# Feed-forward of a hybrid transformer: one-hots in two pieces, no drain ahead of the weighing, the last expert's score as three f16 columns, and the third part of h made by ScalarE

### What is the reference?

```python
def _L0_ffn_ref(hidden_states, Wq, keys, down_embed, up_embed, Wg, Wu, Wd):
    HEADS, NUM_EXPERTS, NUM_KEYS, TOPK = 4, 2048, 128, 8
    q = hidden_states @ Wq.T                       # two halves of 4 heads x 64
    sim = jnp.einsum('pbthn,hkpn->pbthk', q, keys)
    sx, ix = jax.lax.top_k(sim[0], TOPK)
    sy, iy = jax.lax.top_k(sim[1], TOPK)
    all_scores = (sx[..., :, None] + sy[..., None, :]).reshape(b, t, HEADS, TOPK * TOPK)
    all_indices = (ix[..., :, None] * NUM_KEYS + iy[..., None, :]).reshape(b, t, HEADS, TOPK * TOPK)
    scores, pk = jax.lax.top_k(all_scores, TOPK)
    indices = jnp.take_along_axis(all_indices, pk, axis=-1)
    down, up = down_embed[indices], up_embed[indices]
    w = jnp.einsum('btd,bthkd->bthk', hidden_states, down)
    w = jax.nn.silu(w) * jax.nn.softmax(scores, axis=-1)
    experts_states = jnp.einsum('bthk,bthkd->btd', w, up)
    mlp = jax.nn.silu(hidden_states @ Wg.T) * (hidden_states @ Wu.T) @ Wd.T
    return mlp + experts_states

x = x + attn_a(layernorm(x)); x = x + ffn(layernorm(x))
x = x + attn_b(layernorm(x)); x = x + ffn(layernorm(x))
```

### What does the change do?

VectorE makes the one-hots in two operations: groups 0 to 7 right after the candidates are chosen, ahead of `add_output` and `gate_mlp`, and groups 8 to 31 where all stood before. The drain and semaphore between the last gated bank and `weigh` are gone: TensorE's `outputs` waits for `g_free` to be 2, and ScalarE no longer waits for `act_free`. In `ffn2` an increment of `x_done` ahead of `weigh` is gone as well. ScalarE makes the third part of h from PSUM in place of GpSimd, normalises ahead of the first expert bank and copies h ahead of the third; TensorE turns h one bank of experts earlier. The last expert's score is three f16 matmuls of one column, from a column appended to `w_high` and `w_low`, in place of the f32 one.

```diff
--- before.py
+++ after.py
@@ -41,11 +41,11 @@
 
 
         LOW_SCALE = 2048.0
-        SIM, GATE, UP, DOWN, W_END = 0, 8 * KEYS, 8 * KEYS + 512, 8 * KEYS + 1024, 8 * KEYS + 1024 + 2048
+        SIM, GATE, UP, DOWN, LAST = 0, 8 * KEYS, 8 * KEYS + 512, 8 * KEYS + 1024, 8 * KEYS + 1024 + 2048
+        W_END = LAST + 1
         w_high = sb("w_high", [D, W_END], F16)
         w_low = sb("w_low", [D, W_END], F16)
         up_rows = sb("up_rows", [P, CH, D])
-        last_down = sb("last_down", [D, 1])
         last_up = sb("last_up", [P, D])
         key_no = sb("key_no", [P, KEYS], F16)
         exponents = sb("exponents", [P, 2])
@@ -159,7 +159,7 @@
         ps_t = ps_pv[:, 0, :]
         ps_out = ps_pv[:, 1, :]
 
-        n_first, n_rest = 12, 10
+        n_first, n_rest = 13, 9
         X_CHUNKS = 4
         X_EDGE = [c * (NT // 2) // X_CHUNKS for c in range(X_CHUNKS + 1)]
         loaded = sem("loaded")
@@ -188,10 +188,8 @@
         w_ready = sem("w_ready")
         w_free = sem("w_free")
         act_ready = sem("act_ready")
-        act_free = sem("act_free")
         g_ready = sem("g_ready")
         g_free = sem("g_free")
-        hid_ready = sem("hid_ready")
         out_ready = sem("out_ready")
         best_ready = sem("best_ready")
         exps_ready = sem("exps_ready")
@@ -459,9 +457,8 @@
 
             pool.wait_ge(ht_copied, 1)
             pool.sem_inc(ht_copied, -1)
-            pool.tensor_tensor(h_parts[:, p, 1, :], h_t[:, p, :], h_parts[:, p, 0, :], ALU.subtract)
-            pool.tensor_scalar(h_parts[:, p, 2, :], h_t[:, p, :], 1.0 / LOW_SCALE, None,
-                               ALU.mult).then_inc(h_parts_ready, 1)
+            pool.tensor_tensor(h_parts[:, p, 1, :], h_t[:, p, :], h_parts[:, p, 0, :],
+                               ALU.subtract).then_inc(h_parts_ready, 1)
 
         def normalise(eng, k, p):
             eng.wait_ge(rstd_ready, 1)
@@ -473,27 +470,33 @@
             eng.wait_ge(ht_done, 1)
             eng.sem_inc(ht_done, -1)
             eng.activation(h_parts[:, p, 0, :], bank[:, 0:P], ACT.Copy)
-            eng.activation(h_t[:, p, :], bank[:, 0:P], ACT.Copy).then_inc(ht_ready, 1)
+            eng.activation(h_t[:, p, :], bank[:, 0:P], ACT.Copy)
             eng.drain().then_inc(ht_copied, 1)
+            eng.activation(h_parts[:, p, 2, :], bank[:, 0:P], ACT.Copy, scale=1.0 / LOW_SCALE).then_inc(ht_ready, 1)
 
         def turn_h(pe, p, bank=ps_t):
             pe.wait_ge(h_ready, 1)
             pe.sem_inc(h_ready, -1)
             pe.transpose(bank[:, 0:P], h[:, p, :], ident[:, :]).then_inc(ht_done, 1)
 
-        def last_sim(pe, p):
+        def parts_of_h(pe):
             pe.wait_ge(ht_ready, 1)
             pe.sem_inc(ht_ready, -1)
-            mm(pe, ps_t[:, P:P + 1], h_t[:, p, :], last_down[:, :]).then_inc(last_done, 1)
+            pe.wait_ge(h_parts_ready, 1)
+            pe.sem_inc(h_parts_ready, -1)
+
+        def last_sim(pe, p):
+            for n, w in enumerate((w_high, w_high, w_low)):
+                i = mm(pe, ps_t[:, P:P + 1], h_parts[:, p, n, :], w[:, LAST:W_END], start=n == 0, stop=n == 2)
+            i.then_inc(last_done, 1)
 
         def sims(pe, p, with_last=True):
+            parts_of_h(pe)
             if with_last:
                 last_sim(pe, p)
 
             pe.wait_ge(sim_free, 1)
             pe.sem_inc(sim_free, -1)
-            pe.wait_ge(h_parts_ready, 1)
-            pe.sem_inc(h_parts_ready, -1)
             for b in range(2):
                 s = slice(SIM + 512 * b, SIM + 512 * b + 512)
                 for n, w in enumerate((w_high, w_high, w_low)):
@@ -1040,19 +1043,22 @@
 
 
         def ffn_dve(dve, part):
-            def one_hots(dve, p):
+            ONES_AHEAD = 8
+
+            def turn_key_numbers(dve):
 
                 dve.wait_ge(y_no_ready, 1)
                 dve.sem_inc(y_no_ready, -1)
                 dve.transpose(y_pair_t[:, :], y_pair[:, :])
                 dve.drain()
-                two_by_two = [P, G32, KEYS // 2, 2]
-                dve.tensor_tensor(onehot[:, p, :, :].rearrange("p g (k two) -> p g k two", two=2),
-                                  key_no[:, :].rearrange("p (k two) -> p k two", two=2).unsqueeze(1)
-                                  .to_broadcast(two_by_two),
-                                  y_pair_t[:, :].bitcast(F16).rearrange("p (g two) -> p g two", two=2).unsqueeze(2)
-                                  .to_broadcast(two_by_two),
-                                  ALU.is_equal).then_inc(onehot_ready, 1)
+
+            def one_hots(dve, p, g0, g1):
+                two_by_two = [P, g1 - g0, KEYS // 2, 2]
+                return dve.tensor_tensor(
+                    onehot[:, p, g0:g1, :].rearrange("p g (k two) -> p g k two", two=2),
+                    key_no[:, :].rearrange("p (k two) -> p k two", two=2).unsqueeze(1).to_broadcast(two_by_two),
+                    y_pair_t[:, g0:g1].bitcast(F16).rearrange("p (g two) -> p g two", two=2).unsqueeze(2)
+                    .to_broadcast(two_by_two), ALU.is_equal)
 
             def gate_mlp(dve, p):
 
@@ -1086,9 +1092,6 @@
                         return t.rearrange("p c (q g) -> p c q g", q=QUAD)[:, :, :, 8 * b:8 * b + 8]
                     gb = ps_g[:, (b + p) % 2, :].rearrange("p (c q g) -> p c q g", q=QUAD, g=8)
                     dve.tensor_tensor(part(hid[:, :, :]), gb, part(act[:, p, 0:16, :]), ALU.mult).then_inc(g_free, 1)
-                if banks[-1] == 3:
-                    dve.drain().then_inc(hid_ready, 1)
-                    dve.sem_inc(act_free, 1)
 
             def inverse_sums(dve):
 
@@ -1113,18 +1116,17 @@
             def step(dve, k, p):
                 if not at(k, 0):
                     choose(dve)
+                turn_key_numbers(dve)
+                one_hots(dve, p, 0, ONES_AHEAD)
                 if not at(k, 0, 1):
                     add_output(dve, k - 2)
                 gate_mlp(dve, p)
-                one_hots(dve, p)
+                one_hots(dve, p, ONES_AHEAD, G32).then_inc(onehot_ready, 1)
                 if not at(k, 0):
                     gate_experts(dve, 1 - p, (0, 1))
                 inverse_sums(dve)
                 if not at(k, 0):
                     gate_experts(dve, 1 - p, (2, 3))
-                if part == 2 and not at(k, 0, 1):
-
-                    dve.sem_inc(x_done, 1)
                 weigh(dve, p)
                 if not at(k, NT - 1):
                     sorted_keys(dve, k + 1)
@@ -1142,8 +1144,7 @@
                         pair_stats_dve(dve, k, k % 2)
                 gate_experts(dve, 1, (0, 1, 2, 3))
                 if part == 2:
-
-                    dve.sem_inc(x_done, 1)
+                    dve.drain().then_inc(x_done, 1)
                 add_output(dve, NT - 1)
                 if part == 2:
                     dve.drain().then_inc(x_done, 1)
@@ -1165,14 +1166,13 @@
                     store(sp, k - 2)
 
             def store(sp, k):
-                sp.wait_ge(x_done, 1)
-                sp.sem_inc(x_done, -1)
                 sp.dma_start(out[:, bass.ts(k, D)], xt(k)).then_inc(stored, 16)
 
             def end(sp):
                 if part == 2:
-                    store(sp, NT - 2)
-                    store(sp, NT - 1)
+                    for k in (NT - 2, NT - 1):
+                        sp.wait_ge(x_done, k + 3 - NT)
+                        store(sp, k)
             run_steps(sp, lambda sp: None, step, end)
 
         def ffn_pool(pool, part):
@@ -1270,17 +1270,15 @@
                 eng.sem_inc(sw_last_free, -1)
                 eng.activation(sw_last[:, p:p + 1], ps_t[:, P:P + 1], ACT.Silu).then_inc(sw_last_ready, 1)
 
-                eng.wait_ge(act_free, 1)
-                eng.sem_inc(act_free, -1)
                 silu(eng, p, 16, p).then_inc(w_free, 1)
                 eng.drain().then_inc(gate_ready, 1)
-                silu(eng, p, 0, 1 + p).then_inc(w_free, 1)
                 if not at(k, NT - 1):
                     normalise(eng, k + 1, 1 - p)
+                silu(eng, p, 0, 1 + p).then_inc(w_free, 1)
                 silu(eng, p, 4, 2 + p).then_inc(w_free, 1)
-                silu(eng, p, 8, 3 + p).then_inc(w_free, 1)
                 if not at(k, NT - 1):
                     copy_ht(eng, 1 - p)
+                silu(eng, p, 8, 3 + p).then_inc(w_free, 1)
                 silu(eng, p, 12, 4 + p).then_inc(w_free, 1)
                 eng.drain().then_inc(act_ready, 1)
                 eng.wait_ge(score_ready, 1)
@@ -1316,7 +1314,7 @@
                     pe.wait_ge(w_free, 1)
                     pe.sem_inc(w_free, -1)
                     hidden(pe, ps_w[:, (b + 1 + p) % 2, :], DOWN + 512 * b, p).then_inc(w_ready, 1)
-                    if b == 2 and not at(k, NT - 1):
+                    if b == 1 and not at(k, NT - 1):
                         turn_h(pe, 1 - p)
 
             def outputs_mlp(pe, p, chunks):
@@ -1347,8 +1345,8 @@
                     i.then_inc(g_ready, 1)
 
             def outputs(pe, p):
```

(9 more changed lines are left out.)

### What did one profiled run look like?

How to read it: one execution, slowest core, us unless ns; L and a number is a source line. 1 busy time by engine, 2 the same in 40 slices (tenths; PEclk the granted TensorE clock), 3 DMA queues, 4 the chain that set the end, 5 groups by cost and what they waited for, 6 DMA issues and landing times. The chain is left out here.

```text
span 2723.4 us, 88412 instructions
## 1 busy us (share of the span) xinstructions
PE 2528.3 (93%) x29840; PEld 2117.7 (78%) x29840; DVE 2181.9 (80%) x6379; ACT 1488.9 (55%) x2757; POOL 1729.2 (63%) x2505
## 2 busy tenths in 40 slices
PE   5889999999999998769999999889999999999998
PEld 4779999999999998335555555489989989988997
DVE  5778888888888887657777777478888888888886
ACT  4655555555555554427777777655555555555553
POOL 4667787787787777442222222167787787787785
PEclk9999999999999999979999999999999999999999
DMA  3000000000000000343333333001000000000000
GB/s 127 0 13 19 16 19 19 15 19 19 16 18 19 19 16 21 127 97 56 54 54 54 54 54 54 17 19 24 19 24 24 19 24 24 19 24 24 19 24 23
DMA packets 214627, 89.26 MB, mean 33 GB/s; under 512 B 146464, under 2 KB 196896, under 8 KB 213792
## 3 DMA queue, kind: packets, MB, share of 16 engines
q1 hardware_dynamic: 214560, 88.40, 14.2%
HBM read 21.24 MB, written 16.78 MB: 14 GB/s over the span
## 5 line engine op out<-in xcount | busy, mean ns | idle before, releaser
L274 PE MATMUL ps_g<-diag,onehot 128*128 128x64 f16 x8192 | 523.8, 246 | 25.7 <-PEq L1341 12.0
L274 PEld LDWEIGHTS ps_g<-diag,onehot 128*128 128x128 f16 x8192 | 477.2, 123 | 55.1 <-issue 50.5
L274 PE MATMUL ps_w<-h_parts,w_high 128*128 128x128 f16 x5120 | 486.5, 220 | 34.4 <-PEq L1317 33.4
L1257 ACT ACTIVATE act<-ps_w 128x512 f32<-128x512 f32 x640 | 381.0, 595 | 214.4 <-ACTq L1256 213.7
L274 PEld LDWEIGHTS ps_pv<-up_rows,hid 128*128 128x128 f32 x4096 | 477.1, 192 | 21.8 <-issue 4.1
L274 PE MATMUL ps_pv<-up_rows,hid 128*128 128x128 f32 x4096 | 478.3, 275 | 3.2 <-PEq L1351 3.1
L274 PE MATMUL ps_w<-h_parts,w_low 128*128 128x128 f16 x2560 | 457.9, 220 | 0.0
L794 DVE TENSOR_REDUCE row_max<-ps_sim 128x2 f32<-128x512 f32 x512 | 345.2, 690 | 132.0 <-DVEq L793 126.8
L274 PEld LDWEIGHTS ps_w<-h_parts,w_high 128*128 128x128 f16 x5120 | 394.5, 98 | 66.2 <-issue 53.9
L1291 ACT ACTIVATE w_parts_t<-weight_t 128x512 f16<-128x512 f32 x128 | 80.7, 630 | 639.7 <-ACTq L1290 639.7
L1088 DVE TENSOR_TENSOR hid<-ps_g,act 128x512 f32<-128x512 f32 x512 | 340.8, 684 | 94.2 <-DVEq L1083 94.1
(11 more groups left out here) (142 smaller groups left out, 4806.7 us busy)
## 6 DMA issues: line engine op xcount, KB each, us to landing
diag<-w_parts_t SPq DMA_DIRECT2D x512, 64.0 KB, 2.0
q_pads<-q_xt SPq DMA_DIRECT2D x256, 64.0 KB, 2.1
qkv_scratch<-qkv_sb SPq DMA_DIRECT2D x32, 384.0 KB, 2.4
rows<-qkv_scratch SPq DMA_DIRECT2D x32, 384.0 KB, 4.5
x_all<-in_x SPq DMA_DIRECT2D x4, 1024.0 KB, 12.3
out_x<-x_all SPq DMA_DIRECT2D x64, 64.0 KB, 1.5
w_full<-in_down_t SPq DMA_DIRECT2D x1, 1024.0 KB, 6.2
up_rows<-in_up_rows SPq DMA_DIRECT2D x1, 1024.0 KB, 13.8
```

The source lines that it names most:

```text
L274: return pe.matmul(o, l, r, start=start, stop=stop)
L1257: return eng.activation(act[:, p, c:c + 4, :].rearrange("p c t -> p (c t)"), ps_w[:, b % 2, :], ACT.Silu)
```

### How long did it take before?

| what | value |
|---|---|
| time of three runs | median 2721.46 us (2720.58 to 2723.47) |
| the profiled execution | 2725.26 us, its span 2723.4 us |
| busy share of the span | TensorE (PE) 93%, VectorE (DVE) 80%, GpSimd (POOL) 63%, ScalarE (ACT) 55% |
| steps of the feed-forward | 128 (64 in each of the two): `onehot` is written x128 |
| a step of `ffn1` | 14.47 us (transposes of `weight` start at 599.20 and 613.67) |
| a step of `ffn2` | 14.67 us (`mv` is aggregated at 2207.08 and 2221.75) |
| `onehot` on DVE | 401.5 us in all, 3137 ns each |
| `over` on POOL | 404.7 us in all, 3162 ns each; other POOL operations of the same shape take 1160 ns |
| granted clock of TensorE | 1.00 in every stretch of the feed-forward looked at |

### Did it help?

Faster: a run takes 3.0% less time than it did.

The changed kernel took 2642.92 us (median of four runs, 2641.78 to 2643.76) against 2722.47 for the kernel before (here the median of four runs, the three listed above and one more): a ratio of 0.9703, with a 95% interval of 0.9691 to 0.9715.

What follows compares the result with a forecast made beforehand. The prediction took VectorE's chain to set the feed-forward step, with TensorE close behind. Its terms, 64 x 0.27 + 64 x 0.38 = 17 + 24 = 41 us less, gave 2681 us, range 2662 to 2704.

Steps and rivals of the forecast that it cites:

- What bounds the kernel: In the 128 feed-forward steps VectorE's chain sets the step, with TensorE close behind at 0.3 us idle per 14.5 us step.
- The ceiling: TensorE could follow down to 0.3 + 0.15 = 0.45 us less a step, 58 us in all, at most.
- the cheaper column: On TensorE, three f16 columns may take 0.2 us where the f32 column takes 0.36, saving about 0.15 us.
- The drain: On VectorE before weighing: costs 0.34 us a step in ffn1, 0.54 in ffn2; counted 0.27 and 0.43, the latter held to 0.38.
- The two pieces: VectorE's split one-hots: no work removed, the first piece trades waiting with GpSimd's scores; counted as 0.
- The slower side: First one-hot piece delays GpSimd's scores, so Exp and third gated bank come 0.2 us later beyond savings: about 2745 us, chance 0.06.

### Why was the prediction wrong: the right direction and chain, a gain half of the true one?

**The cause of the measured outcome.** The kernel is 79.6 us faster for two reasons. A shorter chain on VectorE gave 47: the change without TensorE's, ScalarE's and GpSimd's parts took 2677.93 us, where the kernel before, run beside it, took 2725.08. A shorter sequence on TensorE gave the 35 from there to 2642.92. (That adds up to 82 because the kernel before was at 2722.47 when the changed kernel was timed.) The second came only because VectorE's chain had been shortened first: the same parts alone made the kernel 14 us slower (2739.37 us). The step, 14.48 us in `ffn1` and about 14.6 in `ffn2`, went to 14.21 and then to 13.90.

**What bounds the kernel: right.** The prediction had VectorE's chain set the step with TensorE close behind. With only the parts of TensorE, ScalarE and GpSimd, the steps of `ffn1` stayed at 14.47 us, and TensorE's wait ahead of the third spread bank (the third `ps_g` bank that it fills with spread weights in a step) stayed too: 0.82 us from the MLP's outputs to that bank, against 0.53 where nothing is waited for.

**The ceiling: this step failed.** The prediction took TensorE's busy share, 489.11 of 500 us, for 0.3 us of idle time in a step, added 0.15 for the cheaper column, and concluded that 0.45 us a step, 58 us in all, was the most the change could give. It gave 0.58 us a step in `ffn1` and about 0.7 in `ffn2`. The busy share hides idle time, because a matmul's recorded length runs on while the next could already be issued: four matmuls of the MLP's outputs are listed with 0.69 us, yet the next group follows 0.53 us behind their start where it waits for nothing. By starts, TensorE lost 0.27 us in `ffn1` ahead of the third spread bank (0.80 us against 0.53). Ahead of the third bank of experts (pre-activations in `ps_w`) it lost more: its weight loads stood still for 0.34 us there. The first wait vanished when VectorE came sooner (3.06 to 2.79 us from the first to the third spread bank); turning h inside the second took 0.20 us off (3.91 to 3.71 us from `UP` to the first spread bank); and the f16 column 0.12 to 0.13. Together that is 0.59 us a step in `ffn1`, where the prediction allowed 0.45 at most and counted 0.27, or 0.32 on average over both feed-forwards.

The second wait is not gone. From `UP` to the third bank of experts TensorE took 2.37 us before (602.78 to 605.15) and takes 2.37 now (600.32 to 602.69); turning h only moved into it, and its weight loads still stand still for 0.24 us. TensorE's code waits there for ScalarE's SiLU of the first bank of experts to free the bank, and that SiLU begins 1.63 us behind `UP` in both kernels (604.41 and 601.95). So the 13.90 us are TensorE's sequence with one wait for ScalarE left in it.

**The drain: the mechanism right, its cost on VectorE put too small, its worth in kernel time near.** The prediction took the listed idle time ahead of weighing, 0.34 and up to 0.54 us, as the drain's whole cost and kept 0.27 and 0.43 of it, in `ffn2` capped at 0.38. By starts, the last gated bank and the weighing are 1.04 us apart in `ffn1` before and 0.60 after, so 0.44 us went, more than the idle time says, because without a drain the next operation begins before the one ahead of it has ended in the record (608.92 + 0.69 is 609.61; the weighing starts at 609.52). In kernel time this part came out near its term: with the drain, its increments and ScalarE's wait removed, and nothing else, the kernel took 2680.09 us, 45 us less, where the prediction's whole sum was 41. TensorE's sequence of 14.21 us stopped it there. The shortfall lies in the parts to which the prediction's sum gave nothing.

The weighing grew from 0.69 to 0.80 us in the changed kernel. That is not the drain's doing: with the drain alone removed it took 0.68 (at 605.80). In the changed kernel GpSimd's `share` begins 0.17 us ahead of the weighing (609.35); with the old order of ScalarE and of turning h it begins 0.13 us behind it (600.80 and 600.67), and the weighing is back at 0.68.

The Trainium skill, in "VectorE: DVE Perf Modes", section "The DRAIN you can't avoid", says that a pipeline flush follows every operation whether or not it raises a semaphore, and that the semaphore costs nothing extra. What was removed here is another thing, a drain written out as an instruction of its own with increments behind it, and it did cost: 0.44 us from start to start, on top of the 0.60 that two operations stand apart without it.

**The two pieces: this step failed outright.** "Splitting removes no work" is true, and "I count it as 0" does not follow. The one-hots took as much as before (1.04 + 2.11 us against 3.14), but the stretch from choosing to the first gated bank fell from 5.78 to 5.42 us. The order of waits counted for most of it. Before, a drained VectorE stood for 0.46 us ahead of adding the output, going through two waits; now it stands 0.23 us ahead of a single wait, and the addition follows the first piece with no idle time listed. The kernel before shows the same behind a shorter operation: its transpose of the key numbers, with that single wait ahead of it, starts at 605.57, before the MLP's gating has ended (604.96 + 0.69), with no idle time listed. The remaining 0.13 us lie in operations that start closer upon one another (the one-hots and the operation behind them 3.06 us before, 0.96 + 2.03 now). With the pieces alone the kernel took 2687.19 us, 38 us less. That the waits pass behind the running piece is read from these gaps; no run took them apart from the piece. On top of the missing drain the pieces gave only 2 us more (2680.09 to 2677.93, and the single times of the two overlap). What they give behind TensorE's shorter sequence no run shows. By an estimate from the distances, VectorE's step of 14.48 us less the drain's 0.44 is 14.04, above TensorE's 13.90, so there the pieces would count again.

**Parts that overlap, parts that need each other.** The drain alone gave 45 us, the pieces alone 38, both 47: each by itself already brought the steps to TensorE's own sequence of 14.21 us (the pieces left `ffn2` at 14.31), so the second found hardly anything left. On top of both, undoing the f16 column costs 14 us and undoing the new order 21, near the 35 that separate 2677.93 from 2642.92. The prediction's sum subtracted from VectorE's chain alone and used TensorE's list just as a cap, set too low, so it never priced that those parts would become worth their full length.

**The slower side: not seen.** The prediction feared that a first piece would hold back GpSimd's scores until Exp and the third gated bank came late. The shifted scores did move behind the first piece but finished while the second ran (603.21 with 1.16 us, beside the second piece from 603.87), and Exp came in time: 5.92 us behind the choosing (606.40), where it had been 6.18. The change does hold parts that are slower alone, TensorE's, ScalarE's and GpSimd's together by 14 us. The timeline shows where, in `ffn2`: with h's third part off GpSimd, its addition to `x` begins just ahead of the weighing. That this part rather than another brings the addition forward is argued, not shown.

### What carries over to other kernels?

Do not take an engine's busy share for its slack. Take the distances from start to start in one step, compare each with the same pair of groups where nothing is waited for, and do so for both engines. Without their waits for each other, the longer of the two lists is the step, before a change and after it. So parts on one engine do not add up once the other engine's list is the longer one (45 and 38 us gave 47), and a part that does nothing alone (or costs 14 us) can be worth its full length behind another. When an engine has just been drained, try a long operation that is ready there, with the operations that have several waits behind it; here that took 0.36 us off the stretch.

### What did the runs show of the hardware?

GpSimd and VectorE took turns here even on short operations, and which of them started first decided who waited. `weight` took 0.69 us where it began 0.12 us ahead of GpSimd's addition, and the addition 0.89; where the addition began 0.04 us ahead, it took 0.45 and `weight` 0.96. The order turned in a kernel whose GpSimd had one operation of 0.54 us less to do, and whose `ffn2` was 14 us longer over its 64 steps. The Trainium skill, in "SBUF — State Buffer", section "Who interferes with whom", states that a VectorE instruction with two SBUF inputs contends with a GpSimd instruction that reads SBUF and that issue order decides who blocks. By that rule the trace agrees: `weight` reads `over` and `score_e`, both in SBUF, and the lengths traded are 0.27 and 0.44 us.

The same shows in `over`: 3162 ns on average beside one long piece of one-hots, and 2655 ns beside the shorter second piece. In both it ends 1.02 us after the one-hots (610.02 and 609.00 before, 607.00 and 605.98 now), where other GpSimd operations of its shape take 1160 ns.

Three f16 columns cost less than one f32 column: 0.10 against 0.23 us until the key scores start, both at a granted clock of 1.00, the level of 2.4 GHz. With the f32 column put back the changed kernel took 2656.87 us, 14 more.
